# Two queues for the spread of the cross keys' rows

## The diff under test

The two transfers of a `kspread` (and the two of the mask's rows, for masked jobs) become two tasks of the planner: the even half stays on GpSimd's queue, the odd half is issued by the sync engine on its own. Each half waits for the last use of the old keys and for all three stores, as before. TensorE waits for one semaphore of each half. In the planner a half takes 0.7 us of its engine and 7 us of the bus, where the whole took 1.4 us of GpSimd and 14 us of the bus; tasks that came after the spread now come after both halves.

```diff
--- before.py
+++ after.py
@@ -189,7 +189,7 @@
     if name == "kstore":
         return [("pool", 0.8), ("bus", (6.5, 4.5, 2.5)[t[2]]), ("dma", DMA_LATENCY)]
     if name == "kspread":
-        return [("pool", 1.4), ("bus", 14.0), ("dma", DMA_LATENCY)]
+        return [(("pool", "sp")[t[2]], 0.7), ("bus", 7.0), ("dma", DMA_LATENCY)]
     if name == "qr":
         return [("pe", 0.8), ("act", 0.7)]
     if name == "kr":
@@ -397,7 +397,8 @@
             if label in ("part1", "part2") and kind(j) == CROSS:
                 done_part = [add("kstore", j, int(label[4]), after=parts + done_part)]
         if kind(j) == CROSS:
-            add("kspread", j, after=[("kstore", j, 2)] + ([last_scores(old)] if old else []))
+            for a in range(2):
+                add("kspread", j, a, after=[("kstore", j, 2)] + ([last_scores(old)] if old else []))
         else:
             made = parts + ([last_scores(old)] if old else [])
             for quad in range(NQUAD):
@@ -440,12 +441,12 @@
     add("load_soon", Job(0, 0), after=[("clear", Job(FIRST_CROSS.p, B - 1))])
     waiting[("op", Job(0, 0))].append(("load_soon", Job(0, 0)))
 
-    add("load_rest", Job(1, B - 1), after=[("kspread", Job(1, B - 1))])
+    add("load_rest", Job(1, B - 1), after=[("kspread", Job(1, B - 1), a) for a in range(2)])
     for t in waiting:
         if t[0] in ("op", "qproj", "kproj") and (t[1].p > 1 or t[0] == "op" and t[1].p == 1):
             waiting[t].append(("load_rest", Job(1, B - 1)))
 
-    add("amask", Job(MASKED, 0), after=[("kspread", Job(1, B - 1)), ("load_mask", Job(0, B - 1))])
+    add("amask", Job(MASKED, 0), after=[("kspread", Job(1, B - 1), 0), ("kspread", Job(1, B - 1), 1), ("load_mask", Job(0, B - 1))])
     add("load_mask", Job(0, B - 1), after=[("load_rest", Job(1, B - 1)), ("tsu1", Job(0, B - 1))])
     for t in waiting:
         if t[0] in ("load_ctx",) and masked(t[1]) and t[1].b == 0 or t == ("kproj", Job(3, 0), 0):
@@ -488,7 +489,7 @@
 
     def rows_made(j, quad):
 
-        return [("qr", j, quad)] + ([("kspread", j), ("clear", Job(FIRST_CROSS.p, j.b))] if kind(j) == CROSS else [("kr", j, quad)])
+        return [("qr", j, quad)] + ([("kspread", j, 0), ("kspread", j, 1), ("clear", Job(FIRST_CROSS.p, j.b))] if kind(j) == CROSS else [("kr", j, quad)])
 
     def more_maxima(k):
 
@@ -841,8 +842,9 @@
         q_rows = Signal(sem("q_rows"), [a[1:] for a in tasks("qr", on="act")])
         k_rows = Signal(sem("k_rows"), [a[1:] for a in tasks("kr", on="dve")])
         k_stored = Signal(sem("k_stored"), key_jobs[CROSS], 16 * 3)
-        k_spread = [Signal(sem(f"k_spread{b}"), [(j, n) for j in key_jobs[CROSS] if j.b == b for n in range(4 if masked(j) else 2)], 16)
-                    for b in range(B)]
+        k_spread = {(a, b): Signal(sem(f"k_spread_{'even' if a == 0 else 'odd'}{b}"),
+                                   [(j, n) for j in key_jobs[CROSS] if j.b == b for n in range(2 if masked(j) else 1)], 16)
+                    for a in range(2) for b in range(B)}
         quads = [a[1:] for a in tasks("nm", on="pool")]
         max_ready = Signal(sem("max_ready"), [a[1:] for a in tasks("nm", on="dve")])
         max_split = Signal(sem("max_split"), [q + (n,) for q in quads for n in range(4)])
@@ -945,6 +947,19 @@
             else:
                 wait_apart(eng, k_split[k].sem, k_split[k].at((j, f"part{c}", len(KCHUNK[k]) - 1)))
 
+        def spread_half(eng, j, a):
+
+            b = j.b
+            if same_kind_before(j) is not None:
+                wait_last_use(eng, same_kind_before(j))
+                apart(eng)
+            wait_apart(eng, k_stored.sem, k_stored.at(j))
+            eng.dma_start(kx[CROSS, b][HALF * a + MAX_ROWS:HALF * a + MASK_ROW, :, :], by_head(kp_d[CROSS, b], a)).then_inc(k_spread[a, b].sem, 16)
+            if masked(j):
+                wait_apart(eng, amask_stored, 16)
+                eng.dma_start(kx[CROSS, b][HALF * a + MASK_ROW:HALF * a + ALL_ROWS, :, :],
+                              amask_d[b].unsqueeze(1).to_broadcast([3, NPAIR, SK])).then_inc(k_spread[a, b].sem, 16)
+
         def split_keys(eng, ops, j, label, c):
 
             k = kind(j)
@@ -1027,6 +1042,8 @@
                     sp.dma_start(ctx_n[:, 0:TAIL, 0:D], t["ctx"][j.b][0:TAIL * 128, :].rearrange("(c k) d -> k c d", k=128))\
                         .then_inc(ctxn_loaded.sem, 16)
                     sp.dma_start(ctx_n[0:TAIL_ROWS, TAIL, 0:D], t["ctx"][j.b][TAIL * 128:SK, :]).then_inc(ctxn_loaded.sem, 16)
+                elif name == "kspread":
+                    spread_half(sp, j, task[2])
                 elif name == "clear":
                     wait_apart(sp, setup_dve, N_CONST)
                     for a in range(2):
@@ -1175,7 +1192,8 @@
                             if k == SELF:
                                 pe.wait_ge(k_rows.sem, k_rows.at((j, pair // 2)))
                             elif pair == 0:
-                                pe.wait_ge(k_spread[j.b].sem, k_spread[j.b].at((j, 3 if masked(j) else 1)))
+                                for a in range(2):
+                                    pe.wait_ge(k_spread[a, j.b].sem, k_spread[a, j.b].at((j, 1 if masked(j) else 0)))
                                 if same_kind_before(j) is None:
                                     pe.wait_ge(keys_set[j.b], 2 * 16)
 
@@ -1676,19 +1694,8 @@
                 elif name == "kstore" and k == CROSS:
                     wait_key_part(pool, j, task[2])
                     store_part(nc.gpsimd, kp_d[k, b], k_part[k], task[2], K_BLOCKS, KEYS[k], k_stored)
-                elif name == "kspread" and k == CROSS:
-                    if same_kind_before(j) is not None:
-                        wait_last_use(pool, same_kind_before(j))
-                        apart(pool)
-                    wait_apart(pool, k_stored.sem, k_stored.at(j))
-                    for a in range(2):
-                        nc.gpsimd.dma_start(kx[k, b][HALF * a + MAX_ROWS:HALF * a + MASK_ROW, :, :], by_head(kp_d[k, b], a))\
-                            .then_inc(k_spread[b].sem, 16)
-                    if masked(j):
-                        wait_apart(pool, amask_stored, 16)
-                        for a in range(2):
-                            nc.gpsimd.dma_start(kx[k, b][HALF * a + MASK_ROW:HALF * a + ALL_ROWS, :, :],
-                                                amask_d[b].unsqueeze(1).to_broadcast([3, NPAIR, SK])).then_inc(k_spread[b].sem, 16)
+                elif name == "kspread":
+                    spread_half(pool, j, task[2])
                 elif name == "amask":
 
                     pool.wait_ge(mask_all, 16)
```

## The program it belongs to

```python
def _mha(q_in, kv_in, ...):                       # 256 queries, 256 or 1601 keys, H=16, dk=8
    Q = (q_in @ wq + bq).reshape(B, Sq, H, dk).transpose(0, 2, 1, 3)
    K = (kv_in @ wk + bk).reshape(B, Skv, H, dk).transpose(0, 2, 1, 3)
    V = (kv_in @ wv + bv).reshape(B, Skv, H, dk).transpose(0, 2, 1, 3)
    scores = jnp.einsum('bhqd,bhkd->bhqk', Q, K) / math.sqrt(dk)
    probs = jax.nn.softmax(scores, axis=-1)
    return jnp.einsum('bhqk,bhkd->bhqd', probs, V).transpose(0, 2, 1, 3).reshape(B, Sq, D) @ wo + bo
...
x = _L0_xattn_ref(ctx_1024, x, ...)               # self, cross, feed forward
x = _L1_xattn_ref(x, ctx_1024, ...)               # causal self, cross, feed forward
x = _L2_xattn_ref(x, ctx_1024, mask_BxS2_ff1, ...)  # masked cross
x = _L3_xattn_ref(x, ctx_1024, ctx_1024, ...)     # linear attention
```

## The kernel as it stood

| what | us |
|---|---|
| time, median of 3 runs | 685.6 |
| profiled execution, its own span on the slowest core | 689.9 |
| TensorE matmuls busy | 586.5 (85%) |
| VectorE busy | 525.2 (76%) |
| ScalarE busy | 472.9 (69%) |
| GpSimd busy | 162.4 (24%) |
| spread of one half: median from issue to landing, 12 of them | 17.6 |

### One profiled run, no edit

How to read it: one execution, slowest core, us unless ns; L and a number is a source line. 1 busy time by engine, 2 the same in 40 slices (tenths; PEclk the granted TensorE clock), 3 DMA queues, 4 the chain that set the end, 5 groups by cost and what they waited for, 6 DMA issues and landing times. The chain is left out here.

```text
span 689.9 us, 16431 instructions; the slowest of 8 cores (671.7 to 689.9 us)
## 1 busy us (share of the span) xinstructions
PE 586.5 (85%) x6380; PEld 277.7 (40%) x6380; DVE 525.2 (76%) x1014; ACT 472.9 (69%) x639; POOL 162.4 (24%) x341
## 2 busy tenths in 40 slices
PE   3978757999999898997999989989999798889981
PEld 2644423333454343444544434523345343433331
DVE  5687386999878659796889799659995789799804
ACT  2669414788768586766866877748876678768880
POOL 2445301043333430011110173334010221011001
PEclk9999765899999999899999999989999899999995
DMA  4244998300056620039000003853059010000000
GB/s 106 78 151 66 149 298 108 40 1 3 3 168 111 111 91 2 1 51 143 1 3 21 29 30 129 163 72 120 26 68 134 1 48 2 2 1 10 1 2 8
DMA packets 12567, 44.06 MB, mean 64 GB/s; under 512 B 1206, under 2 KB 6328, under 8 KB 12362
## 3 DMA queue, kind: packets, MB, share of 16 engines
q0 software_dynamic: 5440, 29.84, 23.6%
q1 hardware_dynamic: 6764, 12.23, 6.4%
q10 hardware_dynamic: 288, 0.95, 0.4%
HBM read 27.67 MB, written 15.04 MB: 62 GB/s over the span
## 5 line engine op out<-in xcount | busy, mean ns | idle before, releaser
L1493 DVE TENSOR_REDUCE part_max<-work 128x1 f32<-128x512 f32 x576 | 360.1, 682 | 65.2 <-PE work L1186 61.7
L1316 ACT ACTIVATE probs<-work 128x1024 f32<-128x1024 f32 (+2 forms) x344 | 333.3, 1015 | 80.5 <-PE work L1104 67.1
L1123 PE MATMUL out_bank<-probs,vx 128*9 128x256 f32 (+2 forms) x2752 | 188.7, 389 | 3.6 <-issue 2.2
L1186 PE MATMUL work<-kx,qx 51*128 51x512 bf16 (+5 forms) x928 | 163.4, 330 | 16.2 <-issue 6.3
L1104 PE MATMUL work<-qx,kx 51*128 51x256 bf16 (+3 forms) x1312 | 121.1, 277 | 25.8 <-ACT probs L1316 14.2
L1186 PEld LDWEIGHTS work<-kx,qx 51*128 51x128 bf16 (+1 forms) x928 | 47.8, 94 | 123.1 <-issue 73.9
L1123 PEld LDWEIGHTS out_bank<-probs,vx 128*9 128x9 f32 (+1 forms) x2752 | 58.3, 91 | 81.1 <-issue 41.8
L1104 PEld LDWEIGHTS work<-qx,kx 51*128 51x128 bf16 (+3 forms) x1312 | 52.8, 96 | 88.1 <-ACT probs L1316 36.5
L1726 POOL CAST max_part<-neg_max 128x8 bf16<-128x8 f32 x40 | 7.9, 197 | 245.9 <-DVE neg_max L1507 204.7
L1335 ACT CAST qx<-work 3x512 bf16<-3x512 f32 x80 | 45.7, 572 | 13.7 <-PE work L1225 11.9
L1145 PE MATMUL work<-q_part,pick_q 128*128 128x256 bf16 x240 | 34.6, 311 | 12.3 <-DVE q_part L1523 11.3
(11 more groups left out here) (147 smaller groups left out, 541.8 us busy)
## 6 DMA issues: line engine op xcount, KB each, us to landing
kx<-k_parts POOLq DMA_DIRECT2D x12, 1200.8 KB, 17.6
k_parts<-k_part POOLq DMA_DIRECT2D x6, 1200.8 KB, 6.9
k_parts<-k_part POOLq DMA_DIRECT2D x6, 800.5 KB, 5.0
ctx_n<-in_ctxT_dram SPq DMA_DIRECT2D x5, 800.5 KB, 6.1
k_parts<-k_part POOLq DMA_DIRECT2D x6, 400.2 KB, 3.4
w_rest<-in_w_rest_dram SPq DMA_DIRECT2D x2, 930.0 KB, 14.3
phi<-in_mask_dram SPq DMA_DIRECT2D x2, 800.5 KB, 6.0
ctx_n<-in_ctx_dram SPq DMA_DIRECT2D x2, 768.0 KB
```

Of the source, the lines that this page charges most:

```text
L1123: last = nc.tensor.matmul(out_bank[HEAD_SUMS * h4:HEAD_SUMS * h4 + VW, seen], vx[k, j.b][0:m, tl, 4 * quad + h4, :], probs[0:m, slot, a, p ...
L1186: return nc.tensor.matmul(o_, qx[j.b][half, pair, 128 * i:128 * i + 128], kx[k, j.b][half, pair, at:at + n], start=start, stop=stop, tile_ ...
L1316: nc.scalar.activation(prob, score, ACT.Exp).then_inc(probs_ready.sem, 1)
L1493: nc.vector.tensor_reduce(part_max[:, slot - 2, h4, i, c:c + 1], s[:], AX_X, ALU.max).then_inc(free, 1)
```

## A guess before measuring

No transfer was taken to bound most of the span: TensorE and VectorE trade the long pole. 685.6 us less 2 us at the first spread gave 683.6 us, range 677 to 690.5 us.

## Timing with the edit

New time over old: 1.0111, so slower.

| kernel | time, median us | ratio to the kernel before | 95% interval | profiled execution: spans of the cores, us |
|---|---|---|---|---|
| before | 686.03 (beside this one) | 1 | | 671.7 to 689.9 |
| changed | 694.68 | 1.0111 | 1.007 to 1.0152 | 686.5 to 692.2 |

The change made the kernel 1.1% slower. The first 100 us of the changed kernel and the rest tell different stories. These are lines of the page of the changed kernel, parts 1 and 2: busy time of each engine, then in 40 slices the busy tenths of TensorE and ScalarE and TensorE's granted clock in tenths of full speed.

A forecast was written before the change was run, and what follows sets the result against it.

The forecast's parts named there:

- The planner sees the spread done only about 0.7 us sooner, but that can reshuffle the order everywhere, by some microseconds either way.: Whole task order: the spread ends about 0.7 us sooner for the planner, and reordering may shift time some microseconds either way.
- the strongest way to the other side: Replanned order worsens the maxima or a batch's closing chain by more than 2 us, ending near 689 us; slower: chance 0.34.
- I put the likely yield at 2 us: First spread, 23.8 us from issue to first cross maxima: two issues side by side likely save 2 us.
- The 3.38 us of idle time ahead of the first cross maxima: TensorE's idle time before the first cross maxima at 82.07 us; all goes if a quarter of the 23.8 us goes.
- a second queue might overlap what the engines wait for inside their packets: First spread: DMA engines 0.9 or more busy at only 106 to 150 GB/s, so a second queue may overlap some waiting.
- Later spreads have no TensorE wait to give back.: Spreads after the first: no TensorE wait for cross keys shows there, so no gain was counted.
- That load then moves some 20 us back ... its first user is far off: Rest of the weights, issued at 84.65 us: falls some 20 us back behind the second batch's odd half; first user far off.

## Looking back

### Why the prediction was wrong

**The main cause.** The prediction was 683.6 us, 2 us faster; the change measured 694.68 us, 1.1% slower. The planner reordered the tasks, and that order costs 20 us: with the changed kernel's two queues and the old order of tasks, got by pricing a half at 7.1 instead of 7.0 us of bus, the time is 674.74 us. With the new order and the old single queue it is 704.33 us. By the ratios to the kernel before, the order costs 2.7% with one queue and 3.1% with two, 19 to 21 us; the queues give back 2.0% in the old order and 1.6% in the new one, 11 to 14 us. The measured loss of 1.1% is the difference.

**What the order does wrong.** In the planner's model the second batch's keys are in place 4.3 us sooner. This lets the preparation of the mask, 16 us of GpSimd, slip in front of the split of one group of maxima (GpSimd splits them into bf16 parts, TensorE transposes these, and ScalarE's exponentials need the result). The model makes that split 12.6 us late and moves the transpose from entry 184 of TensorE's list to entry 198, behind a run of maxima. On core 6 GpSimd had done both by 141.2 us, so the lateness was not there on the chip, but the list is fixed: the transpose ran at 150.23 us, ScalarE was 4.31 us busy of the 10 from 140 us on, and TensorE's granted clock was 0.51 for the 10 after (0.50 or 0.51 on all eight cores). One more condition in the planner, which puts the mask's preparation behind that split, took the kernel to 675.97 us with ScalarE at 9.52 us and the clock at 1.00 in those stretches. At the output projection of the first cross attention of batch 0 core 6 of the changed kernel is at 198.56 against 184.50 us with that condition, 14.1 us of the 18.8 us by which it is behind at the last such mark; the distance shrinks to 4.4 us and grows again in between. How much of it each later change of the list costs was not taken apart.

**"The planner sees the spread done only about 0.7 us sooner, but that can reshuffle the order everywhere, by some microseconds either way."** This is the step that failed. The 0.7 us, one price less on GpSimd, was read off the stage list. I did not follow it through the shared bus: in the planner the first batch's spread ends 1.7 us sooner, and for the second batch the order of a store and a load turned round and made it 4.3 us. And the reshuffle cost 20 us, not some. I had named it as the strongest way to the other side, with 689 us, and still gave faster the better chance. The range ended at 690.5 us, 4 us short; that it was no more is luck, since the gain of the queues, set 9 to 11 us too low, hid about half of what the order cost.

**"I put the likely yield at 2 us"**, of two queues instead of one. Right in sign, too small by a factor of six: they gave 13 us in the old order. At the first spread, where the prediction looked for it, 2 us was near: two queues for the first spread of each batch alone gave 0.5%, 3.4 us. The 3.38 us of idle time ahead of the first cross maxima did go, as did the 2.52 and 2.99 us on the two other cores that had waited long there. The reason I gave, that a second queue might overlap what the engines wait for inside their packets, did not hold: the spread moves 104 to 160 GB/s in most slices with two queues too, and the pair of halves takes 20.6 to 23.3 us from its first issue where it took 20.6 to 23.6 us. What counted was the start. The sync engine had no other task in front of it and issued its half 5.1 to 7.45 us before GpSimd came to its own. The Trainium skill says on its page "DMA: Bandwidth & Descriptors", section "Issuing engines are not separate DMA queues", that whichever engine starts them, DMAs run on the same 16 engines, and that issuing from several saves only the time of the issue. The unchanged rate agrees. What was saved here is not that time, 0.6 to 0.7 us for a half, but the wait for the work that stands in front of the issue in GpSimd's list.

**"Later spreads have no TensorE wait to give back."** Wrong, and it hid the larger part. With the old order, two queues for the first spread of each batch alone gave 682.83 us (0.9951 of the time before), for the other four alone 678.67 us (0.9902). No wait of TensorE named a spread there, but the last spread sat in front of the context load, and that load's landing released a 4.4 us pass of GpSimd onto VectorE's split of the queries: a cast of 0.3 us took 4.27 us. The wait showed as TensorE waiting for VectorE, 2.95 to 4.19 us on the eight cores, and on seven of them the granted clock fell behind it, so that 24 matmuls took 5.17 us on core 4 instead of 2.78 us. In the kernel with two queues for the first spreads alone, three cores escaped the collision and took 88.1 or 88.2 us between two output projections around it, the other five 92.3 to 93.8 us. This holds for the old order; in the new one the pass comes 13 us after the split with one queue as with two, and where the queues' gain of 1.6% lies there was followed only so far that 7.4 of the 10.1 us are there by the output projection of the causal attention of batch 0. The Trainium skill, "GPSIMD Engine Reference", section "1. Specifications", says that the two engines share their way into SBUF and contend when VectorE runs in a two-port mode or has two SBUF inputs. The stretched subtraction of `q_part` from `q_full` (up to 3.28 us in the kernel before, 0.41 us alone) has two inputs and agrees; in what mode the stretched cast ran no run here shows.

**"That load then moves some 20 us back ... its first user is far off"**, said of the rest of the weights, which the sync engine now issues behind its half of the second spread. The second part held: nothing in the kernels with two queues points to a cost. On core 4 the load was issued at 84.65 us before, at 86.88 us in the changed kernel and at 94.33 us with two queues and the old order. So it moved back 2 or 10 us and not 20, since the second spread itself came sooner.

### What to carry to other kernels

When a list scheduler fixes the order at build time, a change has two parts, what it does on the chip and what it does to the list; hold the list still, run the transport alone and then the order alone, before judging either. Here 0.1 us in a price separated 674.74 from 694.68 us, so look first at which decision flipped and whether the chip has the wait that the planner saw. And a transfer that no one seems to wait for can still set when an engine off the path starts, and what it then collides with.

### What the runs showed of the hardware

Three things I had not expected. VectorE's cast of 128x256 from f32 to bf16 took 0.29 us alone and 4.27 us beside GpSimd's 4.53 us pass, and it ended within 0.2 us of the end of that pass. The spread of rows from DRAM into 48 partitions kept the DMA engines busy at 104 to 160 GB/s in most slices, with one queue or two, while 381 to 392 GB/s went through the same engines at the stores behind it. And TensorE's granted clock was 0.51 for the 10 us from 150 us on in the changed kernel, after a stretch (145 to 150 us) in which it was 3.88 of 5 us busy, its matmuls released singly by VectorE with 0.21 us between them; in the kernel with the condition added it was busy 9.52 us of the 10 from 140 us on and the clock stayed at 1.00 through the 10 after.
